# A small VectorE product of two SBUF tiles, rewritten to read one of its inputs from PSUM

**Profile.** How to read it: one execution, slowest core, us unless ns; L and a number is a source line. 1 busy time by engine, 2 the same in 40 slices (tenths; PEclk the granted TensorE clock), 3 DMA queues, 4 the chain that set the end, 5 groups by cost and what they waited for, 6 DMA issues and landing times.

```text
span 1057.2 us, 31050 instructions
## 1 busy us (share of the span) xinstructions
PE 983.3 (93%) x9622; PEld 869.7 (82%) x9622; DVE 990.3 (94%) x3859; ACT 933.4 (88%) x2884; POOL 591.5 (56%) x915
## 2 busy tenths in 40 slices
PE   4578999999999999999999999999999999999874
PEld 4577888888888888888888888888888888888664
DVE  5479999999999999999999999999999999999983
ACT  4369999998999999999999999999999999999882
POOL 3545465665556566555556655465665555566542
PEclk8689999999999999999999999999999999999997
DMA  5136676676666778676776866677777676767553
GB/s 174 34 68 101 118 129 118 123 143 109 118 122 122 124 124 143 113 122 123 124 121 122 139 125 109 119 128 117 121 143 115 120 128 118 118 121 130 110 92 80
DMA packets 435619, 124.99 MB, mean 118 GB/s; under 512 B 416512, under 2 KB 434688, under 8 KB 435456
## 3 DMA queue, kind: packets, MB, share of 16 engines
q1 hardware_dynamic: 435456, 123.01, 65.6%
HBM read 13.90 MB, written 8.39 MB: 21 GB/s over the span
## 4 chain that ended last, share of the span: by engine, by line
PE 77%; DVE 13%; issue 4%; ACT 3%; DMA 1%; SPq 1%; POOL 0%; POOLq 0%; ACTq 0%; DVEq 0%
PE bank L355 17%; PE bank L356 14%; PE bank L357 14%; PE bank L372 14%; PE bank L396 14%; DVE probs L667 4%; DVE planes L689 3%; PE bank L448 3%; ACT bank L531 2%; ACT planes L542 1%; DVE scales L682 1%; DVE ot_lo L696 1%; DMA w_raw_v<-in_L_gnn_w_qkv 1%; DVE rsums L675 1%; DVE x_in L705 1%
## 5 line engine op out<-in xcount | busy, mean ns | idle before, releaser
L531 ACT ACTIVATE bank<-probs,negmax 128x256 f32<-128x256 f32 x768 | 364.1, 476 | 15.6 <-DVE negmax L667 9.6
L542 ACT ACTIVATE planes<-bank,scales 128x256 f16<-128x256 f32 x768 | 320.1, 474 | 52.1 <-DVE scales L682 50.2
L689 DVE SCALAR_TENSOR_TENSOR planes<-bank,scales,planes 128x256 f16<-128x256 f32 x768 | 330.5, 474 | 6.4 <-ACT planes L542 3.6
L667 DVE CUSTOM_DVE_ANT_0 probs<-bank,mask 128x256 f32<-128x256 f32 x768 | 287.5, 413 | 6.0 <-PE bank L372 6.0
L396 PE MATMUL bank<-turned,v 128*64 128x256 f16 x2816 | 180.3, 276 | 19.5 <-issue 15.1
L396 PEld LDWEIGHTS bank<-turned,v 128*64 128x64 f16 (+1 forms) x2816 | 146.2, 110 | 40.9 <-issue 28.7
L372 PE MATMUL bank<-k_hi,q_hi 64*128 64x256 f32 x768 | 132.1, 330 | 20.3 <-DVE negmax L667 13.1
L531 ACT ACTIVATION_READ_ACCUMULATOR bank<-probs,negmax 128x1 f32 x768 | 150.7, 196 | 0.0
L372 PEld LDWEIGHTS bank<-k_hi,q_hi 64*128 64x128 f32 x768 | 78.2, 187 | 62.0 <-issue 52.1
L355 PE MATMUL bank<-xt_hi,w_hi_k 128*128 128x256 f32 x384 | 116.1, 302 | 13.0 <-DVE xt_lo L631 13.0
L355 PE MATMUL bank<-w_hi_o,ot_hi 128*128 128x256 f32 x384 | 115.3, 300 | 5.4 <-DVE ot_lo L696 5.3
(11 more groups left out here) (100 smaller groups left out, 2669.1 us busy)
## 6 DMA issues: line engine op xcount, KB each, us to landing
x_in<-in_x SPq DMA_DIRECT2D x32, 256.0 KB, 3.1
out<-x SPq DMA_DIRECT2D x32, 256.0 KB, 2.3
turned<-planes SPq DMA_TRANSPOSE x384, 3.2
adj_in<-in_adj SPq DMA_DIRECT2D x32, 64.0 KB, 2.4
probs<-in_L_gnn_w_qkv SPq DMA_DIRECT2D x2, 512.0 KB, 8.7
w_raw_v<-in_L_gnn_w_qkv SPq DMA_DIRECT2D x1, 512.0 KB, 5.9
w_raw_o<-in_L_gnn_w_out SPq DMA_DIRECT2D x1, 512.0 KB, 9.3
probs<-in_L_gnn_Wq SPq DMA_DIRECT2D x1, 256.0 KB, 3.1
```

Of the source, the lines that this page charges most:

```text
L531: e = nc.scalar.activation(e_bank(layer, pair, hh)[:, ic * NODES:(ic + 1) * NODES], probs[layer][pair % 2][:, hh, ic, :], ACT.Exp, bias=ne ...
L542: a = nc.scalar.activation(planes[layer][pair % 2][:, hh, ic, 0, :], e_bank(layer, pair, hh)[:, ic * NODES:(ic + 1) * NODES], ACT.Copy, sc ...
L667: m = nc.vector.tensor_tensor_reduce(out=probs[layer][pair % 2][:, hh, ic, :], in0=s_ps[hh][:, ic * NODES:(ic + 1) * NODES], in1=mask[laye ...
L689: o = nc.vector.scalar_tensor_tensor(planes[layer][i][:, hh, ic, 1, :], e_bank(layer, pair, hh)[:, ic * NODES:(ic + 1) * NODES], scales[la ...
```

**Starting point.**

| | before |
|---|---|
| median of three runs | 1060.43 us (1058.16 to 1061.72) |
| profiled execution, own time | 1059.21 us |
| its span | 1057.2 us |
| mean granted TensorE clock | 0.977 |
| TensorE busy | 983.3 us, 93% |
| VectorE busy | 990.3 us, 94% |
| ScalarE busy | 933.4 us, 88% |
| GpSimd busy | 591.5 us, 56% |

**Computes.**

```python
def layer(x, mask, heads):                       # 4 heads in layer 0, 8 in layer 1; head width 64
    q, k, v = projections(x)                     # layer 1 first normalises x, with gamma and beta
    s = q @ k.T * 64 ** -0.5
    s = where(mask, s, very_negative)
    p = softmax(s, axis=-1)                      # exp(s - max) / sum
    return (p @ v) @ w_out + b_out
x = layernorm(x + layer0(x, adj))
x = layernorm(x + layer1(x, adj | eye))
```

**Patch.** The constant tile `plane`, its memset and its semaphore are removed. The 384 multiplications that made the plane scales from the reciprocals and `plane`, both in SBUF, become one instruction with three operands: the larger of 2^15 and an exponential, read from the PSUM bank of that head, times the reciprocal. The exponential is the first of each half of the bank. No exponential is over 1, so the larger is always 2^15.

```diff
-        plane = sb("plane", [P, CH])

             def plane_scale(layer, pair, hh, g):
                 dve.wait_ge(recip_done[layer], head_count(layer, g, pair, hh))
-                if (layer, pair, hh, g) == (0, 0, 0, 0):
-                    dve.wait_ge(plane_done, 1)
-                nc.vector.tensor_tensor(scales[layer][pair][:, hh, :], rsums[layer][pair][:, hh, :], plane[:],
-                                        ALU.mult).then_inc(scale_done[layer], 1)
+
+                e = e_bank(layer, pair, hh)[:].rearrange("p (c j) -> p c j", c=CH)[:, :, 0]
+                nc.vector.scalar_tensor_tensor(scales[layer][pair][:, hh, :], e, PLANE, rsums[layer][pair][:, hh, :],
+                                               ALU.max, ALU.mult).then_inc(scale_done[layer], 1)

-            nc.gpsimd.memset(plane[:], PLANE).then_inc(plane_done, 1)
```

More of the change, by code:

```diff
@@ L213, in build @@
         v3_done = sem("v3_done")
-        ones_done, plane_done, size_abs, size_done, sizes_done, w_abs_done = sem("ones_done"), sem("plane_done"), sem("size_abs"), sem("size_done"), sem("sizes_done"), sem("w_abs_done")
+        ones_done, size_abs, size_done, sizes_done, w_abs_done = sem("ones_done"), sem("size_abs"), sem("size_done"), sem("sizes_done"), sem("w_abs_done")
         bound_done, bound_out, bound_power, v_scale_done = sem("bound_done"), sem("bound_out"), sem("bound_power"), sem("v_scale_done")
```

**Estimate beforehand.** TensorE and VectorE, busy 93% and 94%, were taken to bound the steady part. The scale's 10 us of the chain, plus some TensorE idle time less returning waits, made 11 us: 1060.4 - 11 is 1049 us, range 1037 to 1058.

**Effect.** New time over old: 0.9753, so faster.

The kernel after the change takes 1034.09 us (median of four runs, 1032.45 to 1037.97) against 1061.08 us for the kernel before in the same comparison: a ratio of 0.9753, 95% interval 0.9716 to 0.9789, or 27 us less. The prediction was 1049 us, with a range of 1037 to 1058. The direction was right and the gain was more than twice the forecast.

The account below looks back on a forecast made before the run.

Parts of the forecast that it names:

- The kind of wait: At the scale, some of the 384 instructions stand in a wait for GpSimd inside the instruction, 34 us in all.
- VectorE's saving: At the 384 scales, some 160 ns each instead of 241 ns, about 31 us less of VectorE's time.
- part of ScalarE's 50.2 us of waiting for scales: Ahead of L542, part of ScalarE's 50.2 us of idle time would go; how much was not stated.
- The price of a PSUM input: At the new scale, one input in PSUM should not have the wait; some 160 ns each expected.
- The rival: Reading PSUM makes each scale 300 ns: 23 us more of VectorE, half on the chain, 1071 us; slower by over 0.3%: 0.07.
- the passage from VectorE to the end: Of about 31 us less VectorE time, not all reaches the end, TensorE being nearly as full; sum 11 us.
- the scale's 1% of the chain: The scale at L682 holds 1% of the chain of waits, about 10 us, which goes at first.
- the idle time that late VectorE work causes TensorE: At TensorE, some idle time caused by VectorE's late maxima and remainders goes too; a little comes back as other waits.

**Why the gain was forecast in kind but at less than half its size.**

The cause of the 27 us is a wait of VectorE for GpSimd. The scale, VectorE's multiplication of the reciprocals by 2^15, had two SBUF tiles of two columns as its inputs. In the trace of the kernel before, 122 of its 384 executions took over 200 ns, all of them begun while GpSimd was at work and 120 of them ended within 25 ns of the end of a GpSimd instruction. With one input in PSUM none takes over 161 ns. That it is GpSimd is read from these ends; no run took its work away. Two kernels separate the two things that the change did. With the new operation and both inputs in SBUF, the scale kept a mean of 244 ns and the kernel took 1060.08 us, as before. With the old operation and one input in PSUM, the scale had a median of 148 ns, none took over 158 ns, and the kernel took 1036.45 us. The Trainium skill, SBUF — State Buffer, in the section Who interferes with whom, says that a VectorE instruction with two SBUF inputs contends with a GpSimd instruction that reads SBUF. Its section Summary: rules for kernel authors says that the second one to issue blocks until the first finishes. The trace agrees: a scale begun 0.42 us into a GpSimd instruction of 1.17 us ended 10 ns after it.

Point by point:

- **The kind of wait was right.** The prediction read it from a mean of 241 ns beside a median of 152 ns, and from the reciprocal on equally small tiles, which has one SBUF input and a mean of 155 ns.
- **VectorE's saving was nearly right**: 31 us were forecast. The records of the scales shrank by 92.5 - 57.9 = 34.6 us, and VectorE's busy time as a whole by 25.9 us.
- **That part of ScalarE's 50.2 us of waiting for scales would go was right**: it fell to 43.6 us.
- **The price of a PSUM input was small, as assumed**: 160 ns were forecast and 151 ns measured. The rival, a new scale of 300 ns and a time of 1071 us, is refuted.
- **The step that failed** is the passage from VectorE to the end: "Not all of it reaches the end, since TensorE is nearly as full as VectorE", with the scale's 1% of the chain, 10 us, as the measure, and a sum of 11 us. It was 27 us, 0.78 of the 34.6. The term that was mis-sized is the idle time that late VectorE work causes TensorE: less what comes back, the prediction put it at 1 us beside the 10. In the traces it is the bulk of the gain. TensorE paused at five places of every step, and the sum of the distances of its 300 matmuls fell from 30.53 to 29.87 us when the waits went, 0.66 us in each of some 28 full steps, or 18 us.

Two readings were wrong in that step. The first was to take an engine's or a line's share of the chain for a price. The chain is one path among several that are nearly equally long, and it changes between kernels that take the same time. The kernel with the new operation on two SBUF tiles, at 1060.08 us, had TensorE at 58% and VectorE at 27% of the chain, where the kernel before, at 1060.6 us, had 77% and 13%. With the waits put back as plain VectorE work, at 1053.6 us, it was 44% and 38%. A line with 1% of the chain was worth 2.5% of the time.

The second was to take TensorE's 93% busy for "nearly as full". The busy share counts records, and matmul records of about 280 ns at distances of some 120 ns also cover the short pauses between them; from 200 to 800 us TensorE showed 589.5 of 600 us busy before, and 599.5 after, with more matmuls in them (5848 and 6021). What the rest of the kernel allows was shown by leaving the scales out altogether: 1032.28 us. That is 28 us under the kernel before and 2 us, which the intervals don't separate, under the kernel after. Between the kernel after and the one without scales, none of the 300 distances from matmul to matmul of a step differs by 10 ns. So there was room for 28 us, and the change took nearly all of it. That TensorE sets this limit is read from its distances; no run took work from it.

How much of a VectorE delay passes to the end was measured by putting plain VectorE work into the kernel after. The four waits of a step put back as 33 us of work, at their own places ahead of four scales, cost 19.5 us, and the longest of them alone 12 us for 20: a share of 0.6. With the four put back TensorE paused again at the five places where it had paused before, and with the longest alone at three of them. Pieces of 327 ns directly ahead of two scales, behind the layer statistics, cost 26 us for 31, a share of 0.8, and pieces of this size directly behind three scales 16 us for 31, a share of 0.5. Short pieces of 97 ns behind every scale, 37 us in all, cost 8 us, a share of 0.2. A third of the short pieces fell into pauses that VectorE already had there, inside the scale's record: the mean distance from the scale to the next start was 101 ns without them, and 67 ns to the piece with them. Where the rest of them was taken up is open. There is no one rate; place and size both count, and these runs do not separate them fully. All these shares are far above the 11 of 31 that the prediction used, but for the short pieces.

What stays open is a part of 7 us. The waits put back as work of their mean length gave 1053.6 us, not 1060.5. About 3 us of this lie in steps of 30.47 instead of 30.56 us and 1.3 us ahead of the first store; one of the four scales varied from 149 to 394 ns where its piece did not, and whether that is the difference was not tried.

**What to carry to other kernels.**

A short instruction whose mean is far over its median (here 241 and 152 ns) may stand in a wait inside its own record, which the idle times of the rows do not show. Multiply the excess by the count, and look for an instruction of another engine that ends when the long cases end. In this small VectorE instruction with two SBUF inputs beside a busy GpSimd, reading one input from PSUM, even a value that does not matter, removed the wait. For what a saving is worth, do not take the share of the chain: take as the upper bound the distance to what the other engines allow, and find that with a kernel that leaves the suspected work out. Before work is called far from a chain, read the engine's order: here extra work "behind the layer statistics" was in truth directly ahead of a scale.

**What the runs showed of the hardware that was not expected.**

- Only a scale that came second was seen to wait. In 29 of the 32 cases GpSimd's difference for the keys (512 columns, two SBUF inputs) began 65 to 80 ns after a scale had begun; its mean was 1274 ns before and 1279 ns after, so it lost nothing that can be seen. The scales that came second stood up to 2245 ns.
- The order of the records' starts does not decide it to the last nanoseconds: of the scales that began inside a GpSimd instruction, 25 began at most 41 ns into it and did not wait.
- For two columns a PSUM input costs VectorE nothing that can be seen: median 152 ns with two SBUF inputs, 148 ns for the same product with one input in PSUM, and 150 ns for the larger-of-and-times form.
- The waits are locked to the step: the same four of twelve scales waited (in 24, 20, 24 and 23 of the 24 middle steps), and the other eight in 2 of 192 cases. Here the collision of two engines with fixed orders was not noise that averages out but a nearly fixed price of each step.
